# Small weights loaded first, GpSimd powers for the last gates, and the last additions and stores rearranged

### Which function is being tuned?

```python
# x (4096,128) f32; adj (4096,4096) 0/1; context (4096,256); 8 experts, H=512, top 2
in_fts = context @ W_common.T
left, right = in_fts @ w_left + b_left, in_fts @ w_right + b_right
logits = left[:, None] + right[None, :]
logits = where(logits >= 0, logits, 0.2 * logits); logits = where(adj <= 0, -inf, logits)
x = x + relu(softmax(logits) @ layernorm(x))
t = layernorm(x)
probs = softmax(t @ Wr + br); top_p, top_idx = top_k(probs, 2); weights = top_p / top_p.sum()
xe = layernorm(t) * ln_g[e] + ln_b[e]
y_e = gelu(xe @ W1[e] + b1[e]) @ W2[e] + b2[e]
out = x + sum over the two experts of weights * y_e
```

### What was edited?

W_common and w_left move to SyncE's queue, ahead of everything else, and w_left gets its own semaphore; w_right becomes ScalarE's first load. x's first piece is loaded before the context and its second before the second mask piece. The folded row of w_left is made and copied later, in other banks, and the statistics of x's first piece come ahead of the context products. The transposes of the second mask piece come behind the first two blocks of sums. The last group's gates are powers of e on GpSimd in place of an exponential on ScalarE. At the end the additions of piece 1 move between the last tiles, those of pieces 2 to 4 wait for all sends, and ScalarE's queue takes half of the last loads and two of the stores. The diff without its unchanged lines:

```diff
@@ -16,6 +16,7 @@
+import math
@@ -176,6 +177,7 @@
+        euler = sb("euler", [P, IT, 2])
@@ -226,7 +228,7 @@
-        ld_small, ld_x, ld_w1, ld_w2 = sem("ld_small"), [sem(f"ld_x{k}") for k in range(T // XT)], sem("ld_w1"), sem("ld_w2")
+        ld_small, ld_left, ld_x, ld_w1, ld_w2 = sem("ld_small"), sem("ld_w_left"), [sem(f"ld_x{k}") for k in range(T // XT)], sem("ld_w1"), sem("ld_w2")
@@ -257,6 +259,24 @@
+        def piece_in(queue, n, o):
+            k, t0, t1 = PIECES[n]
+            queue.dma_start(res[k][:, o, t0:t1],
+                            results[o * N:(o + 1) * N].rearrange("(p t) d -> p t d", p=P)[:, QT * k + t0:QT * k + t1]).then_inc(res_ld[n], 16)
+        def piece_out(queue, n):
+            k, t0, t1 = PIECES[n]
+            queue.wait_ge(summed, n + 1)
+            queue.dma_start(out_v[:, (QT * k + t0) // IT:(QT * k + t1) // IT], by_group(res[k][:, 0, t0:t1])).then_inc(stored, 16)
+        def all_sent(engine):
+            for q in range(UNROLL):
+                engine.wait_ge(sent[q], 32 * ((NT - q + UNROLL - 1) // UNROLL))
@@ -317,14 +337,14 @@
-            for k in range(4):
-                context_in(k)
+            sp.dma_start(wc_sb[:], W_common).then_inc(ld_small, 16)
+            sp.dma_start(wlr[:, 0:1], w_left.rearrange("(h o) -> h o", o=1)).then_inc(ld_left, 16)
-            for k in range(4, 8):
+            for k in range(T // CT):
+            x_in(1)
-            x_in(1)
@@ -396,29 +416,17 @@
-            def piece_in(n):
-                k, t0, t1 = PIECES[n]
-                for o in range(2):
-                    sp.dma_start(res[k][:, o, t0:t1],
-                                 results[o * N:(o + 1) * N].rearrange("(p t) d -> p t d", p=P)[:, QT * k + t0:QT * k + t1]).then_inc(res_ld[n], 16)
-            def piece_out(n):
-                k, t0, t1 = PIECES[n]
-                sp.wait_ge(summed, n + 1)
-                sp.dma_start(out_v[:, (QT * k + t0) // IT:(QT * k + t1) // IT], by_group(res[k][:, 0, t0:t1])).then_inc(stored, 16)
-                piece_in(n)
-            piece_out(0)
-            for q in range(UNROLL):
-                sp.wait_ge(sent[q], 32 * ((NT - q + UNROLL - 1) // UNROLL))
+                for o in range(2):
+                    piece_in(sp, n, o)
+            piece_out(sp, 0)
+            all_sent(sp)
-                piece_in(n)
-            for n in range(1, len(PIECES)):
-                piece_out(n)
+                piece_in(sp, n, 0)
+            piece_out(sp, 3)
+            piece_out(sp, 4)
@@ -434,6 +442,7 @@
+            own.mark(nc.gpsimd.memset(euler[:], math.e))
@@ -571,7 +580,13 @@
+            def last_exp():
+                pool.wait_ge(lg_in, G)
+                nc.gpsimd.tensor_tensor(two[:], euler[:], two[:], ALU.pow).then_inc(lg_exp, 1)
+                last_exp()
@@ -599,9 +614,7 @@
-            act.dma_start(wc_sb[:], W_common).then_inc(ld_small, 16)
-            for col, w in ((1, w_right), (0, w_left)):
-                act.dma_start(wlr[:, col:col + 1], w.rearrange("(h o) -> h o", o=1)).then_inc(ld_small, 16)
+            act.dma_start(wlr[:, 1:2], w_right.rearrange("(h o) -> h o", o=1)).then_inc(ld_small, 16)
@@ -612,8 +625,6 @@
-            act.wait_ge(folded, 3)
-            nc.scalar.activation(wrows[:, 0], ps[:, 2, 0:KC * P], ACT.Copy).then_inc(rows_sb, 1)
@@ -697,6 +708,8 @@
+                act.wait_ge(folded, 3)
+                nc.scalar.activation(wrows[:, 0], ps[:, Y_T, 0:KC * P], ACT.Copy).then_inc(rows_sb, 1)
@@ -772,10 +785,14 @@
-                      6: (lambda: post_exp(G - 1),),
+            piece_out(act, 1)
+            all_sent(act)
+            for n in range(3, len(PIECES)):
+                piece_in(act, n, 1)
+            piece_out(act, 2)
@@ -794,8 +811,6 @@
-            dve.wait_ge(folded, 2)
-            nc.vector.tensor_copy(wck[:].rearrange("p k o -> p (k o)"), ps[:, 1, 0:2 * KC]).then_inc(folded_sb, 1)
@@ -841,12 +856,13 @@
+            dve.wait_ge(folded, 2)
+            nc.vector.tensor_copy(wck[:].rearrange("p k o -> p (k o)"), ps[:, 1, 0:2 * KC]).then_inc(folded_sb, 1)
+            stats_of(0)
+            stats_of(XT // 2)
+            centre(0, XT)
-                if t == 20:
-                    stats_of(0)
-                    stats_of(XT // 2)
-                    centre(0, XT)
@@ -1197,6 +1213,8 @@
+                if isinstance(h, int) and UNROLL * h + q == NT - 1:
+                    add_pair(1)
@@ -1222,24 +1240,26 @@
+            add_rows(1)
-            for n in range(1, len(PIECES)):
+            all_sent(dve)
+            for n in range(2, len(PIECES)):
-            pe.wait_ge(ld_small, 3 * 16)
+            pe.wait_ge(ld_small, 2 * 16)
-                nc.tensor.matmul(ps[:, 2 + 2 * o, 0:KC * P], wlr[:, o:o + 1].broadcast_to([P, P]), wc_sb[:],
+                nc.tensor.matmul(ps[:, 6 - 2 * o, 0:KC * P], wlr[:, o:o + 1].broadcast_to([P, P]), wc_sb[:],
+            pe.wait_ge(ld_left, 16)
-            folded_row(0)
@@ -1352,9 +1372,11 @@
-                    if (b + AHEAD) % JB == 0 and g * NB + b + AHEAD < G * NB:
+                    if (b + AHEAD) % JB == 0 and 0 < g * NB + b < G * NB - AHEAD:
+                    if g == 0 and b == 1:
+                        turn(1)
@@ -1372,8 +1394,8 @@
+            folded_row(0)
-            pe.wait_ge(rows_sb, 2)
```

### What does the profiler show before the change?

How to read it: one execution, slowest core, us unless ns; L and a number is a source line. 1 busy time by engine, 2 the same in 40 slices (tenths; PEclk the granted TensorE clock), 3 DMA queues, 4 the chain that set the end, 5 groups by cost and what they waited for, 6 DMA issues and landing times.

```text
span 459.3 us, 11783 instructions
## 1 busy us (share of the span) xinstructions
PE 422.8 (92%) x3672; PEld 418.4 (91%) x3673; DVE 342.8 (75%) x1044; ACT 321.0 (70%) x617; POOL 238.8 (52%) x435
## 2 busy tenths in 40 slices
PE   2979999999999999999999999989898999999940
PEld 1879999999999999989999999989888999999930
DVE  0999989799788787878787898977677455455652
ACT  1259984973884965684875863478988988989830
POOL 4136312264265164464466365377278888766680
PEclk9999999999999999999999999999999999999985
DMA  7999999999897999889897850122154233222836
GB/s 242 402 387 331 343 387 258 360 363 382 283 299 238 287 330 315 325 226 311 271 299 253 289 182 14 48 65 72 42 142 127 90 92 91 81 85 79 292 115 234
DMA packets 62967, 103.69 MB, mean 226 GB/s; under 512 B 6464, under 2 KB 20448, under 8 KB 62912
## 3 DMA queue, kind: packets, MB, share of 16 engines
q1 hardware_dynamic: 57344, 92.94, 62.1%
q0 software_dynamic: 4848, 9.94, 6.0%
q10 hardware_dynamic: 720, 0.13, 0.2%
HBM read 89.51 MB, written 13.48 MB: 224 GB/s over the span
## 4 chain that ended last, share of the span: by engine, by line
PE 71%; DVE 6%; ACT 6%; DMA 5%; issue 4%; POOL 3%; SPq 2%; ACTq 1%; DVEq 1%; POOLq 0%
PE psum L1299 46%; PE psum L1387 9%; PE psum L1348 7%; PE psum L1283 6%; DVE products L830 2%; DMA w_left_right<-in_L_gnn_w_left 2%; DMA routed_rows<-payload,slot 2%; POOL results L583 1%; PE psum L1334 1%; PE psum L1314 1%; DMA adj_ring<-results 1%; ACT hidden_T L751 1%; ACT mask_ring L599 1%; ACT tile_T_high L739 1%; ACT tile_T_high_less_ln_b L742 1%
## 5 line engine op out<-in xcount | busy, mean ns | idle before, releaser
L1299 PE MATMUL psum<-x_norm_aug,p_buf 128*128 128x129 f32 x2048 | 245.8, 277 | 1.3 <-ACT graph_sums L637 1.0
L1299 PEld LDWEIGHTS psum<-x_norm_aug,p_buf 128*128 128x128 f32 x2048 | 237.4, 193 | 1.9 <-DVE p_buf L1101 1.8
L1101 DVE SCALAR_TENSOR_TENSOR p_buf<-beta_row,right_weight,psum 128x512 f32<-128x512 f32 x256 | 186.2, 743 | 23.6 <-PE psum L1299 17.6
L599 ACT ACTIVATE mask_ring<-adj_ring 128x1024 uint8<-128x1024 f32 x126 | 123.9, 1044 | 3.5 <-DMA adj_ring<-in_adj 3.5
L583 POOL DMA_INDIRECT results<-y_out,tile_dest x78 | 79.5, 1019 | 21.1 <-issue 18.1
L1387 PE MATMUL psum<-wide,hidden_T 128*128 x624 | 76.1, 275 | 1.8 <-ACT hidden_T L751 1.7
L1387 PEld LDWEIGHTS psum<-wide,hidden_T 128*128 128x128 f32 x624 | 72.9, 191 | 2.2 <-issue 2.2
L505 POOL DMA_INDIRECT routed_rows<-payload,slot x64 | 63.2, 987 | 19.3 <-issue 19.0
L1348 PE MATMUL psum<-tile_T_high,w_of_tile 128*128 128x256 f32 x312 | 64.7, 290 | 0.0
L751 ACT ACTIVATE hidden_T<-psum,ln_and_b_columns 128x256 f32<-128x256 f32 x156 | 60.5, 467 | 1.5 <-issue 0.9
L1348 PEld LDWEIGHTS psum<-tile_T_high,w_of_tile 128*128 128x128 f32 x312 | 50.5, 188 | 0.0
(11 more groups left out here) (204 smaller groups left out, 425.0 us busy)
## 6 DMA issues: line engine op xcount, KB each, us to landing
adj_ring<-in_adj SPq DMA_DIRECT2D x64, 1024.0 KB, 9.5
tile_rows<-routed_rows SPq DMA_DIRECT2D x39, 130.0 KB
wide<-in_L_gnn_context SPq DMA_DIRECT2D x8, 512.0 KB, 9.1
x_rows<-in_x SPq DMA_DIRECT2D x4, 512.0 KB, 12.4
wide<-in_L_ffn_W SPq DMA_DIRECT2D x1, 2048.0 KB, 15.2
x_norm_aug<-results SPq DMA_DIRECT2D x4, 512.0 KB, 6.8
left_row<-left_rows SPq DMA_DIRECT2D x7, 256.0 KB, 9.0
results<-y_out,tile_dest POOLq DMA_INDIRECT x78
```

Of the source, the lines that this page charges most:

```text
L599: last = nc.scalar.activation(mring[:, n % RING, at], ring[:, n % RING, at], ACT.Sign)
L1101: nc.vector.scalar_tensor_tensor(pbuf[:, b % DEEP], beta_row[:, g % 2], wv[:, b:b + 1], turned_mask(b), ALU.max, ALU.mult).then_inc(masked, 1)
L1299: last = nc.tensor.matmul(at, pbuf[:, b % DEEP, i * P:(i + 1) * P], xh[:, b], start=(b == 0 and i % 2 == 0), stop=(b == NB - 1), skip_grou ...
```

### What were the times without the change?

| what | us |
|---|---|
| median of three executions | 460.23 |
| profiled execution, its own time | 461.11 |
| its span | 459.3 |
| first matmul starts | 8.89 |
| first graph sum starts | 28.63 |
| PE busy in 29 to 150 | 121.0 of 121 |
| PE busy in 300 to 360 | 54.92 of 60 |
| last result send ends on GpSimd | 447.45 |

### What did the forecast say?

TensorE was taken to bound the graph sums, fully busy from 29 to 150 us. Opening 5.3, exponential 1.9 and end 1.8 us sum to 9.0 us saved, so 451.2 us, range 448.6 to 454.6.

### Did it help?

Change in run time: -0.75%.

The kernel takes 457.0 us (median of four executions, 456.4 to 457.31) against 460.37 us for the kernel before (459.99 to 460.82). The ratio of the new time to the old is 0.9925 with a 95% interval of 0.9908 to 0.9942, that is 3.4 us less, where 9.0 us less were predicted; the time lies outside the predicted range.

The account below looks back on a forecast made before the run.

Parts of the forecast that it names:

- The rearranged opening: Loads and work before the first graph sum: earlier small weights and transposes not waiting on mask tile 1, 5.3 us gained.
- The small weights should be there by about 4.2 us: Opening loads: as first issues of two queues, the small weights land by about 4.2 us; w_left landed at 8.89 us before.
- Which moves the chain up by 4.7 us: Before the first sum: folding matmuls, context products and context dots, starting when w_left lands, come 4.7 us earlier.
- A microsecond saved before the first sum should reach the end: Graph sums: TensorE is fully busy from 29 to 150 us with no mask load holding it up, so opening savings last.
- the second mask tile: Opening: it now loads behind x's second piece and ACT follows it, so 5.3 us was taken for the opening.
- The last group's exponential moved from ScalarE to GpSimd, 1.9 us: Expert tiles: the exponential costs ACT 2.8 us, GpSimd is idle, ACT already regains part by shorter steps; 1.9 us gained.
- Two queues for the last loads and moved additions, 1.5 + 0.3 us: Kernel end: halved issuing and one early store give 1.5 us; additions moved from beside GpSimd's sends give 0.3 us.

### Why was the prediction wrong?

The gain of 3.4 us is made by the powers on GpSimd and the new tail, which is the rearranged last loads, additions and stores. The rearranged opening, from which 5.3 of the predicted 9.0 us were to come, gave nothing that can be measured: with the opening put back and the rest kept, the ratio to the kernel before was 0.9921 (0.9894 to 0.9947), with the whole change 0.9925 (0.9908 to 0.9942). The reason is that the work of the opening now waits for x, context and mask pieces, where before it waited for w_left.

1. **"The small weights should be there by about 4.2 us": right.** w_right came sooner and w_left 0.2 us later. The fold of w_right started at 3.44 us in place of 8.89 us.

2. **"Which moves the chain up by 4.7 us": this step failed.** The chain of folding, context products and first sums was taken to hang on w_left alone. It also needs x and the context, and once the weights came early those came last: the first product on VectorE waited for its context piece until 12.23 us, where it had begun at 10.89 us. The 2.9 us that were left at the first sum come from the later transposes and from x's statistics, which no longer stand among the products. w_left is 128 elements of four bytes, one to a partition, and it was now ahead of x and the context in SyncE's queue, while ScalarE's queue held three more loads of that kind. From 1 to 5.5 us the core moved 53 GB/s, against 249 GB/s in the kernel before. With w_left moved to ScalarE's queue it was 175 GB/s, the first product came at 11.49 us, and the ratio fell to 0.9892 (0.9865 to 0.9918), which overlaps a little with the changed kernel's. Against the kernel with the opening put back, on the same chip, that one was 1.8 us faster (456.24 against 458.0 us, with no run of one inside the other's range), so without w_left at the head of the stream the new opening does pay, if far less than 5.3 us. In the changed kernel the forecast 5.3 us were 2.9 us at the first sum. The Trainium skill, DMA: Bandwidth & Descriptors, section on queues, rings and completion order, says that each DMA engine goes round between the queues it has work for, a packet at a time. The traces fit that, since a small load beside the stream slowed it less than one in front of it (175 against 53 GB/s). The same page's section on issuing engines says that issuing from several engines only saves the issue time; here the change of queue was worth about 1.5 us by the ratios, where an issue takes 0.42 us, so for a load made of four-byte elements the measurement decides.

3. **"A microsecond saved before the first sum should reach the end": this step failed as well, and it cost what step 2 had left.** The first sum did start 2.9 us earlier, at 25.57 us. The step rested on TensorE being fully busy from 29 to 150 us, but that says only that data was there in time for a start at 28.6 us. For a start at 25.6 us it was not: ScalarE waited 5.1 us on mask pieces between 15 and 70 us, where it had been 1.8 us before, VectorE 1.3 us for x, where it had been 0.3 us, and the lead was 0.7 us at 42 us, 0.5 us at 58 us and gone at 75 us. That the data holds the changed kernel back was shown by leaving 1 MB of context out at the same engine work: the changed kernel went from a ratio of 0.9925 to 0.9873 (2.4 us), the kernel before only to 0.9989 (0.9969 to 1.0008). The sums of waits alone would not show it, as they vary: with the opening as before, ScalarE waited 2.3 us and 3.9 us in two other traces. The prediction did name the second mask tile, now behind x's second piece, and then left it out of the sum; that tile reached ScalarE at 26.01 us, 0.5 us later than the 25.47 us at which ScalarE took it before.

4. **The last group's exponential moved from ScalarE to GpSimd, 1.9 us: right.** The two table loads of 1.28 us are gone, the power takes 1.73 us on GpSimd and no engine is seen to wait for it. Alone the powers gave a ratio of 0.9948 (0.9925 to 0.9972), 2.4 us.

5. **Two queues for the last loads and moved additions, 1.5 + 0.3 us: about right.** In the traces of the kernel before and the changed one they are worth 2.0 us, 0.6 of it on GpSimd's sends and 1.4 from the last send to the end; between the traces of the powers alone and of powers and tail 1.5 us; by the ratios of those two 1.2 us. GpSimd is slower beside VectorE's additions: before, its small operation ahead of a send took 1.14 us beside an addition where it takes 0.19 us otherwise, and the last but one send took 1.79 us beside two of them. The Trainium skill, SBUF — State Buffer, section on the two separate sides, states an exclusive lock between the two engines when VectorE has two SBUF inputs and GpSimd's own operation reads SBUF. The trace agrees for the small operation, which ends 0.06 us behind the addition.

What stays open is the size of the opening's share below about 1.4 us, and why, with 1 MB of context fewer, the changed kernel was only 1.4 us ahead in the second group where it had been 2.8 us ahead at the first sum. Four kernels with the old opening reached the same run of sums in the second group between 74.62 and 75.99 us, the changed one at 74.81 us. In two of these four, the one with the opening put back and the one with the powers alone, TensorE's granted clock was at 0.50 of full speed (1.2 GHz) from 20 to 28 us, where it was 1.00 in the kernel before and the changed one; from 8 to 14 us TensorE had been busy for 5.0 and 5.1 of the 6 us at 1.00, as in the kernel before (5.1). Over the whole time this has no cost that can be measured: the executions of the kernel before on those two chips that had the lower mean clock took 461.6 and 461.2 us in the mean, the others 462.3 and 461.4 us.

The lead can also change behind the opening. In six of the seven traces the chain of waits runs near 180 us through a scatter of rows to DRAM that takes 6.4 to 7.6 us, and in the trace of the changed kernel with 1 MB of context fewer its 7.6 us took back 1.2 of the 1.6 us of lead. Whether it does so in most executions was not tried.

### What carries over to other kernels?

An engine that never waits for a load shows that loads are early enough for its present start, but not by how much they are early; before its start is moved up, count the bytes queued ahead of each piece it will need and divide by the rate in the profile. Loads of single four-byte elements are better tried beside the large stream, in another queue, than in front of it; here that was worth about 1.5 us, with intervals that overlap a little. A table switch in the middle of a busy ScalarE can be worth moving even to a slower engine, if that one is idle.

### What did the runs show of the hardware that was not expected?

The order of a few small loads decided the first 5 us: W_common landed 2.1 us after its issue and the first small weight after 2.6 us, but with w_left in the same queue as the stream, ahead of it, the core moved 31 to 77 GB/s between 2.3 and 5.6 us, and above 390 GB/s only after 6.7 us. A power of 128x8 numbers took 1.73 us on GpSimd, of 128x4 numbers 1.06 us.
